# One exponential over two banks in the second attention layers, and a new order of the streams

## The diff under test

ACT takes one exponential over both banks of a pair, 128 x 1024, where it took two of 128 x 512. Its semaphore `e_ok` counts pairs in place of blocks, and the one instruction waits until both blocks of scores are there. In ACT's stream the two steps of a pair become one, and ORDER has other strings for PE, ACT, DVE and POOL (the one for SP is the same). Cut to its core; the strings of ORDER are shown by samples:

```diff
--- before.py
+++ after.py
@@ -363,7 +363,7 @@
         even_ok = signal("even_ok", 4)
         odd_ok = signal("odd_ok", 4)
         s_ps = signal("s_ps", BLOCKS)
-        e_ok = signal("e_ok", BLOCKS)
+        e_ok = signal("e_ok", BLOCKS // 2)
         seam_ps = signal("seam_ps", 1)
         seam_e = signal("seam_e", 1)
         seam_ok = signal("seam_ok", 1)
@@ -880,7 +880,7 @@
                 def scores(i):
                     pair = todo[i:i + 2]
                     if i >= 2:
-                        pe.wait_ge(e_ok.sem, e_ok.at(r, first(a) + i))
+                        pe.wait_ge(e_ok.sem, e_ok.at(r, (first(a) + i) // 2))
                     for k, (g, qt, kt) in enumerate(pair):
                         last = nc.tensor.matmul(ps[:, C0 + k, :], kT[heads_rows(g), g // 2, kt * P:(kt + 1) * P],
                                                 qT[heads_rows(g), g // 2, :, qt * P:(qt + 1) * P], start=True,
@@ -896,7 +896,7 @@
                     quad = todo[KV * n:KV * n + KV]
                     qt, kt = quad[0][1:]
                     seam = a == 1 and qt == 1
-                    pe.wait_ge(e_ok.sem, e_ok.at(r, first(a) + KV * n + KV))
+                    pe.wait_ge(e_ok.sem, e_ok.at(r, (first(a) + KV * n + KV) // 2))
                     if n == 1:
                         pe.wait_ge(o0_ok.sem, o0_ok.at(r, a + 1))
                     for g in range(KV):
@@ -1152,11 +1152,11 @@
                     yield
 
                 def exps(i):
-                    for i in range(i, min(i + 2, len(blocks(a)))):
-                        act.wait_ge(s_ps.sem, s_ps.at(r, first(a) + i + 1))
+                    if i < len(blocks(a)):
+                        act.wait_ge(s_ps.sem, s_ps.at(r, first(a) + i + 2))
                         if i >= PRS:
                             act.wait_ge(pv_ps.sem, pv_ps.at(r, (first(a) + i - PRS) // KV + 1))
-                        nc.scalar.activation(pr[:, i % PRS, :], ps[:, C0 + i % 2, :], ACT.Exp, scale=SCALE1)\
+                        nc.scalar.activation(pr[:, i % PRS:i % PRS + 2, :], ps[:, C0:C0 + 2, :], ACT.Exp, scale=SCALE1)\
                             .then_inc(e_ok.sem, 1)
                         yield
@@ -1597,43 +1597,43 @@
 ORDER = {
     "PE": (
...
-        "eeqqeqeeeqqqeqqeqeqqqqeeqeqqeeqqeeqqeqeeqqqeqeqqqqeeqeeeqeqqelqqlqqqqeqqqqqqeeqlqqqllqeleeqleqllelqq"
...
+        "qeeqqeeeeqqqeeqqqeeqqqqeeqeqqeeqqeeqqeqeqqqeeqqqqeqeqeeeqeqqelqqlqqqqeqqqqqqeelqqlqqlqeleeqleqqqllel"
...
     "ACT": (
...
-        "eqeeqqqqeqeleqlqqlqqeleqeelqleelleeqllelllellqllllqqqqlqqlqleeqlqleeeelleqlllqqeelleqllqleelleeeeeqe"
...
+        "eeqeqqqqeqeleqlqqleqlqeeelqlqeeleeqleqllelqqlqlqqlqqqlqeelqeleeqqlqeeqleeeeqqeelelqeqeleleeleeleelqq"
...
     "POOL": (
-        "eeeqeeleleqlelleleqlelleleqlelleleqlelleleqlelleleqlelllqlelllll"
+        "eeeqeelelqelelleleqlelleleqlelleleqlelleleqlelleleqlelllqlelllll"
     ),
```

More of the change, by code:

```diff
@@ L1599 @@
         "eeeeeeeeqeeqqeqqqqqqqqqqqqqeqeqqqqeqqqqqqqeqeqqqqqqqeqqqqqeqqqeqqqqqqqeqeeqqqeqqeqqqqeqqqqqqqqqqqqqe"
-        "eeqqeqeeeqqqeqqeqeqqqqeeqeqqeeqqeeqqeqeeqqqeqeqqqqeeqeeeqeqqelqqlqqqqeqqqqqqeeqlqqqllqeleeqleqllelqq"
-        "lllqqlqqqqllqqqlqlqeqqlqqlqqeqeeqllleleelqqlqeqqlleeleeleelqeqqeleeqeeqleqqeeqqqleqeqqqqlqqqqqeeqqle"
-        "qlleqqeqlqqqqqqqqqeqqqeeqqlqqllqqeleeqleqlellqqqlllqqlqqqqllqqqlqlqeqlqqqlqqeqeeqllleleelqqlqeqqllee"
-        "leeleelqeqqeleeqeeqleqqeeqqqleqeqqqqlqqqqqeeqqleqlleqqeqlqqqqqqqqqeqqqeeqqlqqllqqeleeqleqlellqqqlllq"
@@ L1604 @@
[L1604 to L1608, removed]
@@ L1609 @@
-        "eqqeleeqeeqleqqeeqqqleqeqqqqlqqqqqeeqqleqllqqqlqqqqqqqqqqqqqqqqqqlqqllqqqlqqlqqqllqlqqqllqlqqlqqqllq"
-        "lqllqleeelelleeleleleeleleeleeleelleeleleleelellllllllllllllllllllllllllllllllllllll"
+        "qeeqqeeeeqqqeeqqqeeqqqqeeqeqqeeqqeeqqeqeqqqeeqqqqeqeqeeeqeqqelqqlqqqqeqqqqqqeelqqlqqlqeleeqleqqqllel"
+        "qqqqllqlqqllqqlqqlqqqqleqlqlqqeeqqeqqqqeleeeeqqqeeqllelqqqeelqeleeleeleelqqeelllqqqqlqqqqqeqeqqelqle"
+        "qqqeqleqlelqqlqqqqqqqqqeqqeeqqqleleelqleqqqleqllqlqqqllqlqqqllqlqqlqqqlellqqeqeeqeeeqqeqleqqleqleqlq"
@@ new lines @@
+        "qelqqqqeeleeleeleeqeleelllqqqqqqlqqqqqeqeqqelqleqqqeqleqlelqqlqqqqqqqqqeqqeeqqqleleelqeleqqlqllqlqqq"
+        "qllqlqqqllqlqqqqqlelqllqeqeeqeeeqqqleqqlqleqqlqelqqqqeeleqeelleeleeleellqeeqqqqqlqqqqqeqeqqelqleqqqe"
+        "qleqlelqqlqqqqqqqqqeqqeeqqqleleelqeleqqlqllqlqqqqllqlqqqllqlqqqqqlelqllqeqeeqeeeqqqeleqqleqleqlqqelq"
+        "qqqeeleeleeleeqeleelllqqqqqqlqqqqqeqeqqelqleqqqeqleqlelqqlqqqqqqqqqeqqeeqqqleleelqleqqqleqllqlqqqllq"
+        "lqqqllqlqqlqqqlellqqeqeeqeeeqqeqleqqleqleqlqqelqqqqeeleeleeleeqeleelllqqqqqqlqqqqqeqeqqelqleqqqeqleq"
@@ L1611 @@
+        "lelqqlqqqqqqqqqeqqeeqqqleleelqeleqqlqllqlqqqqllqlqqqllqlqqqqqlelqllqeqeeqeeeqqqleqqlqleqqlqelqqqqeel"
+        "eqeelleeleeleellqeeqqqqqlqqqqqeqeqqelqleqqqeqlqllqqlqqqqqqqqqqqqqqqqqqlqllqqlqqlqqllqlqqllqlqqqlqllq"
+        "lqllqleeelelleeleeleleelleeleeleelleeleleleelellllllllllllllllllllllllllllllllllllll"
     ),
     "ACT": (
-        "eeeeeeeeeeeqeeqqqqqqeeqqqeeqeqeqqqeqeeqqqeqqeqqeeqqeeqeeqeqqeqqqqqqqeeqeeeeqeqeeeqqeqqeeqeqeeqqeeqee"
-        "eqeeqqqqeqeleqlqqlqqeleqeelqleelleeqllelllellqllllqqqqlqqlqleeqlqleeeelleqlllqqeelleqllqleelleeeeeqe"
@@ L1615 @@
[L1615 to L1619, removed]
@@ L1620 @@
-        "lelllqllllqqqqlqqlqleeqlqleeeelleqlllqqeelleqllqleelleeeeeqeqeeeeeqqqlqqqqqlqlllqqqqqlqlqlqqlqlqllqq"
-        "llqlllllqqllllqqqlqllleleeleleelellelleelleleelleeeellllllllllllllllllllllllllllllllllllllllllll"
+        "eeeeeeeeeeeqeeqqqqqqeeqqqeeqeqeqqqeqeeqqqeqqeqqeeqqeeqeeqeqqeqqqqqqqeeqeeqeeqeeeeqqeeqqeeqeqeeqqeeqe"
+        "eeqeqqqqeqeleqlqqleqlqeeelqlqeeleeqleqllelqqlqlqqlqqqlqeelqeleeqqlqeeqleeeeqqeelelqeqeleleeleeleelqq"
+        "qqqqqlqleqllelqqqeqqleqleeelqleeeelqleqlellqlqqllqqqlqleelqqeleeelqeqeeqeleqqelelqqelqeqeleeleeleeel"
@@ new lines @@
+        "qqqqqqqlqleqllelqqqeqqleqleeelqleeeelqelelqllqlqqllqqqlqeelqlqeeleeleqqqeeleqqleqlqelqeqeleeelleelee"
+        "eeqqqqqqqlqleqllelqqqeqqleqleeelqleeeelqelelqllqlqqllqqqlqeelqlqeeleeleqqeeqeleqqelelqqelqeqeleeleel"
+        "eeelqqqqqqqlqleqllelqqqeqqleqleeelqleeeelqleqlellqlqqllqqqlqleelqqleeeelqeqeeqeleqqelelqqelqeqeleele"
+        "eleeelqqqqqqqlqleqllelqqqeqqleqleeelqleeeelqelelqllqlqqllqqqlqeelqlqeeleeleqqqeeleqqleqlqelqeqeleeel"
+        "leeleeeeqqqqqqqlqlqlllqqqqqlqlqlqqlqlqlqlqlllqllqqqlqllleleeleleeleeleleelleeleeeellllllllllllllllll"
@@ L1622 @@
+        "llllllllllllllll"
     ),
     "DVE": (
[L1624 to L1633, removed]
+        "eeeeeqqeeeqeqeeqeqeqeqeeeqeqqqeeqqqqqqqqeqeqqqqqqqeqqqeqqeqqqeeqeqqeeqeqqeqeqeeeeqeqqqeeqqeeeqeqeeqe"
@@ new lines @@
+        "eqqeeeeqeeqqeeeeqqeqeeqeqqeqeqqeeeeqeqleqeqllqqlqlqqelqeleqqqeqqeeeqeeqqeleqlqqeqeqlleeqeqqlqleqlqlq"
+        "eqleeeeeqeqqeeleeeeqlqeeeqeeeeeeeelqqqlqqqeeqeqqlleleqeqqllllqeqqllqeqqlleqlleqqlelqeqqeeeqeeqqeeqlq"
+        "qleeqllqeeelleqlqqlqeeeqeqleeqeqleeqlqqeeeeqeeqeeeeeeeqeelqqqlqqqeeqeqqlleleqeqqllllqeqqllqeqqlleqll"
+        "eqqleleeqeqqeeqeqqeeqlqeqleqeqellellqlqqlqeeqeqleqeqleqelqqeeeqeeqeeeeqeeeeeeeleeqqqlqqqeeqeqqlleleq"
+        "eqqllllqeqqllqeqqlleqlleqqleleeqeqqeeqeqqeeqlqeqleqeqellelleqlqqlqeeeqeqleeqeqleeqlqqeeeeqeeqeeeeeee"
@@ L1634 @@
+        "qeelqqqlqqqeeqeqqlleleqeqqllllqeqqllqeqqlleqlleqqlelqeqqeeeqeeqqeeqlqqleeqllqeeelleqlqqlqeeeqeqleeqe"
+        "qleeqlqqeeeeqeeqeeeeeeeqeelqqqlqqqeeqeqqlleleqeqqllllqeqqllqeqqlleqlleqqleleeqeqqeeqeqqeeqlqeqleqeqe"
+        "llellqlqqlqeeqeqleqeqleqelqqeeeqeeqeeeeqeeeeeeeleeqqqlqqqeeqeqqlleleqeqqlllqlqqllqqqlqllqqlqqqllqqqq"
+        "qqqlqlllqlqllleeleeleeeeleeeeeeeeeeeeeleeleelleleeelllllllllllllllllllllllllllllllll"
     ),
     "POOL": (
-        "eeeqeeleleqlelleleqlelleleqlelleleqlelleleqlelleleqlelllqlelllll"
+        "eeeqeelelqelelleleqlelleleqlelleleqlelleleqlelleleqlelllqlelllll"
```

## The computation

```python
def sdpa(q, k, v, mask):
    scores = jnp.einsum('bhqd,bhkd->bhqk', q, k) / np.sqrt(HD).astype(np.float32)
    scores = jnp.where(mask, scores, jnp.float32(-1e+30))
    probs = jax.nn.softmax(scores, axis=-1)
    return jnp.einsum('bhqk,bhkd->bhqd', probs, v)
...
x = x + global_latent_attn(rmsnorm(x, norm1_w), ...)   # mask: i >= j
x = x + local_gqa_attn(rmsnorm(x, norm2_w), ...)       # mask: 0 <= i - j < WIN
x = _layernorm(x + _L1_attn_ref(x, ...), axis=-1)
x = _layernorm(x + _L1_ffn_ref(x, ...), axis=-1)
```

## The kernel as it stood

| what | value |
|---|---|
| three runs | 1116.34 us median, 1105.91 to 1117.71 |
| profiled execution, its own time | 1112.23 us |
| its span; granted clock of PE | 1110.5 us; 0.865 of full speed |
| PE busy | 914.2 us, 82% |
| DVE busy | 760.6 us, 68% |
| ACT busy | 569.6 us, 51% |
| the chain that ended last | PE 60%, DVE 19%, ACT 11%, issue 8% |
| 550 to 690 us: PE, DVE, ACT busy | 123.1, 109.4, 83.8 of 140 us |
| 970 to 1111 us: PE, DVE, ACT busy | 83.6, 67.7, 49.3 of 141 us |

### One profiled run, no edit

One profiled execution on the slowest core, in us unless ns is written; L12 is line 12 of the kernel. 1 busy time (PEld: TensorE's weight loads), 2 busy tenths in 40 slices (PEclk: granted clock), 3 DMA queues, 4 the chain that ended last, 5 costly groups with the idle time before them and its releaser, 6 DMA issues.

```text
span 1110.5 us, 18458 instructions
## 1 busy us (share of the span) xinstructions
PE 914.2 (82%) x6280; PEld 562.6 (51%) x6280; DVE 760.6 (68%) x2756; ACT 569.6 (51%) x1450; POOL 88.6 (8%) x132
## 2 busy tenths in 40 slices
PE   2569879888989798979988898979897999896544
PEld 1335557545755565555654575546545564454111
DVE  2274766778677977788678867796779774376233
ACT  1445443866357644855295626673576434551441
POOL 0110110101001100110010000110011000000000
PEclk9758869898989899889989998989988995887556
DMA  6020020010000200020002000010002000000000
GB/s 202 0 73 1 15 63 1 1 56 23 1 6 17 63 1 6 2 77 1 1 6 72 7 1 6 16 63 1 6 9 65 1 1 6 1 1 5 1 1 5
DMA packets 12500, 24.50 MB, mean 22 GB/s; under 512 B 4413, under 2 KB 9118, under 8 KB 10870
## 3 DMA queue, kind: packets, MB, share of 16 engines
q1 hardware_dynamic: 12406, 23.31, 6.9%
HBM read 22.12 MB, written 1.18 MB: 21 GB/s over the span
## 4 chain that ended last, share of the span: by engine, by line
PE 60%; DVE 19%; ACT 11%; issue 8%; SPq 1%; DVEq 0%; POOL 0%; DMA 0%; POOLq 0%; ACTq 0%
PE ps L692 6%; PE ps L791 5%; PE ps L811 5%; PE ps L792 4%; PE ps L605 4%; PE ps L704 3%; PE ps L903 3%; PE ps L892 3%; PE ps L739 3%; PE ps L710 2%; PE ps L885 2%; PE ps L726 2%; ACT pr L1159 2%; PE ps L589 1%; DVE rank_in L1263 1%
## 5 line engine op out<-in xcount | busy, mean ns | idle before, releaser
L1063 ACT ACTIVATE probs<-sc,neg_top 128x208 f32<-128x208 f32 (+1 forms) x128 | 56.8, 444 | 134.7 <-DVE neg_top L1366 134.5
L1159 ACT ACTIVATE pr<-ps 128x512 f32<-128x512 f32 x160 | 86.5, 594 | 38.8 <-PE ps L892 35.0
L1073 ACT ACTIVATE probsT<-ps 128x384 f32<-128x384 f32 x96 | 46.9, 489 | 86.0 <-PE ps L726 84.9
L1366 DVE CUSTOM_DVE_ANT_0 sc<-ps,cst 128x208 f32<-128x208 f32 (+1 forms) x128 | 43.9, 343 | 57.1 <-PE ps L710 42.4
L1109 ACT ACTIVATE th<-ps 128x256 f32<-128x256 f32 x112 | 42.8, 382 | 74.2 <-PE ps L792 73.9
L791 PE MATMUL ps<-xfT,w 128*128 128x256 f32 x224 | 76.1, 422 | 1.8 <-DVE hid L1423 1.3
L739 PE MATMUL ps<-probsT,lat_win 80*32 80x128 f32 (+1 forms) x256 | 56.9, 308 | 20.4 <-ACT probsT L1073 20.4
L1356 DVE TENSOR_TENSOR got<-ps,rank_turn 96x512 f32<-96x512 f32 x96 | 65.3, 680 | 8.8 <-PE ps L692 8.6
L792 PE MATMUL ps<-xfT,w 128*128 128x256 f32 x224 | 68.5, 388 | 0.0
L1422 DVE SCALAR_TENSOR_TENSOR th<-th,ps 128x256 f32<-128x256 f32 x112 | 47.0, 419 | 26.2 <-ACT th L1109 24.3
L522 POOL TENSOR_TENSOR rstd<-var_e,cst 128x2 f32<-128x2 f32 x32 | 22.1, 692 | 533.8 <-DVE var_e L1251 533.8
(11 more groups left out here) (266 smaller groups left out, 2078.1 us busy)
## 6 DMA issues: line engine op xcount, KB each, us to landing
hot_low<-idx_dram SPq DMA_DIRECT2D x8, 1024.0 KB, 4.9
hot_high<-idx_dram SPq DMA_DIRECT2D x8, 512.0 KB, 6.9
hot_first<-idx_dram SPq DMA_DIRECT2D x8, 384.0 KB, 3.1
w<-in_w SPq DMA_DIRECT2D x3, 896.0 KB
xa<-in_x SPq DMA_DIRECT2D x8, 128.0 KB, 2.6
out<-fin SPq DMA_DIRECT2D x8, 128.0 KB, 1.8
cst<-in_consts SPq DMA_DIRECT2D x1, 570.0 KB
wpj<-in_wpj SPq DMA_DIRECT2D x1, 352.0 KB
```

Of the source, the lines that this page charges most:

```text
L1063: nc.scalar.activation(probs[:, u % 2, 0:n], sc[:, u % 2, 0:n], ACT.Exp, bias=neg_top[:, u % 2:u % 2 + 1], scale=-1.0, accum_out=total[:, ...
L1159: nc.scalar.activation(pr[:, i % PRS, :], ps[:, C0 + i % 2, :], ACT.Exp, scale=SCALE1)\
```

## Timing with the edit

The edit cost 1.9% of the run time.

The kernel after takes 1130.51 us, the median of four runs (1128.03 to 1130.81), beside 1117.03 us of before, measured with it (1105.91 to 1118.1). The ratio of after to before is 1.0192, 95% interval 1.0143 to 1.0241: after is slower, and whether by less or more than 2% is unclear. Measured once more the two gave 1130.7 and 1111.7 us, ratio 1.0155 (1.0112 to 1.0198). Before scatters more than after: its 24 runs of this study lie between 1100.4 and 1118.1 us. So differences of a few microseconds are better read from stretches of the traces than from the times.

What follows compares the result with a forecast made beforehand. PE, busy 82% of the span, was taken as the bound; 5 us saved on ACT lay off the path, later exponentials added 3.8 us, and the remade order gave likeliest -2 us: 1118 us predicted, between 1102 and 1133.

Steps and rivals of the forecast that it cites:

- ACT is off the path, and merging saves about 0.06 us a pair, 5 us in all: ACT's exponentials: merging two that already overlap saves 0.06 us a pair, 5 us of ACT in all, worth little.
- The merged exponential must wait for both hiding matmuls: Pair's own loop: exponential waits for both matmuls, ending 0.46 us later in four drain pairs, 0.25 in eight others; 3.8 us.
- The remade order moves matmuls around waits: Order of all streams: shifts matmuls around waits either way; likeliest -2 us, as one ACT step blocks other streams less.
- The other side, 1104 us, by waits that close: PE's waits for probabilities (32.4 us) and exponentials (7.4): order closes some 14 us, giving 1104 us; faster by over 1%: 0.18.

## Afterwards

### Why the prediction was wrong

Forecast were 1118 us, in a range of 1102 to 1133, and a change within 1% as the likeliest case. The 1130.5 us lie in the range, but they are 13.5 us over the kernel before by the medians and 1.9% by the ratio, and a slowdown of over 1% had been given a chance of 0.24.

The main cause of the measured outcome is the new order of the streams, and not the merged exponential. With the new order and two exponentials of 128x512 the kernel took 1129.05 us beside 1107.01 of before, ratio 1.0216 (1.0158 to 1.0274), about as much as the kernel after. In the five middle rows (1 to 5, both traces cut at the same copies of ACT) the new order takes 611.7 us with either form, the old order 597.6 and 597.1 us. The merging is not free by the times: with the old order and the merged exponential the kernel took 1114.5 us (ratio 1.0066, 1.0023 to 1.011), or 1119.1 us (1.0127, 1.0069 to 1.0184) when the merged one stood at the place of the first of the two old ones. But in the new order it adds nothing that the times or the middle rows show.

- *ACT is off the path, and merging saves about 0.06 us a pair, 5 us in all.* Right. One of 128x1024 took 1023 ns against an estimate of 1.02 us, ACT's busy time in them fell by 4.7 us, and no row got shorter by it. The Trainium skill, "ScalarE: Activation LUTs", section "What ACT_TABLE_LOAD costs", gives 186 ns + 0.833 ns for each element of a partition where scale and bias are immediate, which would be 1039 ns, an estimate, and lets two in a row overlap by about 93 ns. The trace agrees within 2%, and shows 1.07 to 1.08 us for two of 594 ns, an overlap of 0.11 us: most of what a merged instruction saves (2 x 594 less 1023, 0.165 us) had been hidden already.
- *The merged exponential must wait for both hiding matmuls, and ends 0.46 us later in the drain, 0.25 us elsewhere; 3.8 us in all.* Right in kind; by the traces too large in size. In the drain it ended 0.36 us later a pair, and the drain took 1.7 us longer with the merged form in the new order and 1.6 us in the old. In the middle rows nothing of it showed: 611.7 us with and without it in the new order, 597.1 and 597.6 in the old. The 7.5 and 12.1 us by the times of the old order are more than the 3.8 us, and no trace shows where they lie.
- *The remade order moves matmuls around waits, likeliest -2 us.* This is the step that failed. The new order costs 14.1 us in the five middle rows. The forecast priced it only as waits that shrink or grow, and PE's time not busy did not grow but fell by 4.4 us in all. What grew was the time of the same 6280 matmuls, from 914.2 to 937.0 us, as 66 us more of the span ran at 1.2 GHz (366 us in place of 300, worked out from the mean clocks of 0.838 and 0.865).
- *The other side, 1104 us, by waits that close.* The two waits that it named, for normalised probabilities and for the exponentials, did shrink (32.4 to 17.3 and 7.4 to 5.6 us), and the kernel got slower. Others opened in their place, such as the second line here. Waits of PE in the kernel after, us in total, times, longest:

```profile
PE ps L723 <- DVE probs L1375: 17.3, 18, 2.1
...
PE ps L863 <- ACT k_terms L1136: 12.4, 3, 4.1
...
PE ps L885 <- ACT pr L1159: 5.6, 5, 1.1
```

How the order lowers the clock is seen at one place in three of the five middle rows (1, 2 and 5). Timeline of PE in the kernel after, row 5:

```profile
825.67 0.42 PE L742 MATMUL ps<-probsT 128*32 128x32 f32 x8
830.21 0.58 PE L863 MATMUL ps<-ident_b,k_terms 128*128 128x128 bf16 x4 [4.12 <-ACT k_terms L1136]
```

PE's queue has the turning of the query and key terms next and waits 4.1 us for ACT and DVE to make them; before, the longest such stretch in a middle row was 3.1 us. At 827.8 us, within this stretch, the granted clock fell to 0.50 and stayed there for 10.2 us, until 838.0 us. The windows of the kernel after around it show it; a line has the stretch and its length in us, the busy time and instructions of PE, PEld, DVE, ACT and POOL, PE's granted clock (1.00 or 0.50 at an instant), DMA share and GB/s:

```profile
826.10:827.80 1.70, 0.00 (x0) 0.00 (x0) 1.56 (x5) 1.69 (x3) 0.00 (x0) 0.99 0.00 0
827.80:838.00 10.20, 7.19 (x44) 5.79 (x46) 8.21 (x35) 8.04 (x24) 3.39 (x5) 0.50 0.00 0
838.00:845.00 7.00, 7.00 (x63) 3.56 (x64) 4.63 (x20) 5.89 (x10) 0.00 (x0) 1.00 0.02 4
```

In the second line PE is idle for the first 2.4 us and runs at the half clock for the rest. A middle row had 13.7 to 18.7 us at the half clock before, and 23.9 to 30.7 us after.

Rows 3 and 4 have the 30.7 us, and this place does not explain them: their wait for the terms is only 1.0 us. There the clock fell earlier, at 571.8 and 694.6 us, for 20.5 us, after less than 1 us of idle time in the 7 us ahead. Windows of the kernel after around 571.8 us, in the same columns:

```profile
564.80:571.80 7.00, 6.15 (x52) 3.60 (x51) 6.38 (x30) 4.75 (x13) 0.95 (x2) 1.00 0.00 1
571.80:592.20 20.40, 18.21 (x103) 11.13 (x101) 15.70 (x58) 16.89 (x39) 3.81 (x6) 0.50 0.03 8
```

What in the new order sets off these two falls stays open.

That the clock, and not only its company, takes the time is shown in two rows by matmuls whose result nobody reads, put where PE sat idle: where this raised the clock of a row from 0.90 and 0.87 to 0.96, the row fell from 121.9 and 122.7 to 119.9 us, near the 119.0 and 119.7 of before (one profiled execution of each kernel; by the times the filled kernel took 1123.9 us beside 1130.7, with intervals that overlap). Executions of the kernel before have time and clock together too, which alone would prove nothing: one with a span of 1098.6 us had a mean clock of 0.887, one with 1112.9 us had 0.864. With unused matmuls in all rows the kernel took 1135.0 us at a mean clock of 0.900: its middle rows took 607.0 us in place of 611.7, but the rest took 6.4 us more, where the extra matmuls had no idle time to go into. So the mean clock by itself is no measure of time. The middle rows lost 1.1 to 4.3 us each. How that divides between clock and waits where the clock was not held has not been settled, nor what else the merging in the old order costs beside the 1.6 us of the drain.

The Trainium skill, "TensorE: Matmul & The Clock Gate", section "What's actually happening", says that "the default state is throttled, and activity releases the throttle". By this a stretch without work is paid twice, as a wait and as slow matmuls after it. Three of the five middle rows agree: 4.1 us idle, and from within it 10.2 us at 0.50. In rows 3 and 4 the clock fell although PE had been busy for 6 of the 7 us ahead. The same page, section "Terms", puts the penalty at half of the time spent at half clock; for the 66 us more this would be 33 us, an estimate, where PE's busy time grew by 22.8 and the span by 18.4 us. The measured numbers decide: about a third of it was lost. Part of the time at the half clock costs no matmul anything, as in the stretch shown, where PE is idle for 3.0 of its 10.2 us.

### What to carry to other kernels

When a change remakes the order of queues on a kernel that PE bounds, compare PE's busy time at an equal number of matmuls first: if it grows, look at where the granted clock falls, and at what PE did ahead of that, an idle stretch or not, before any wait is counted. And before two instructions are merged to save a fixed cost, read from the timeline whether they overlap already, and what the merged one must wait for that the first of them did not.

### What the runs showed of the hardware

The half clock did not last in proportion to the idle time. At 200 to 205 us PE waits in both kernels for 2.1 us, for the probabilities. The clock was then at 0.50 for 6.8 us in the kernel before and for 17.1 us in the kernel after, though PE was without idle time in either stretch. Windows of before, then of after (us and length, busy time and instructions of PE, PEld, DVE, ACT and POOL, PE's granted clock, DMA share, GB/s):

```profile
202.70:206.50 3.80, 1.72 (x18) 1.14 (x19) 2.52 (x7) 3.74 (x6) 0.00 (x0) 1.00 0.00 0
206.50:213.30 6.80, 6.80 (x43) 4.28 (x42) 5.81 (x31) 4.58 (x21) 0.00 (x0) 0.50 0.01 2
```

```profile
200.50:203.10 2.60, 0.51 (x4) 0.34 (x5) 2.50 (x7) 2.56 (x5) 0.00 (x0) 1.00 0.00 0
203.10:220.20 17.10, 17.10 (x102) 10.19 (x101) 11.71 (x47) 11.77 (x33) 3.35 (x5) 0.50 0.00 1
```

What let the clock return sooner in one than in the other the traces do not say. In rows 3 and 4 of the kernel after it fell for 20.5 us with less than 1 us of idle time in the 7 us ahead. Among PE's work there were many matmuls on tiles of 32 rows or columns (L710, L726 and L742), but the kernel before did those too, at 553 to 560 us of row 3, and there the clock held at 1.00 through them; what set the falls off is not shown. An order that looks dense to a count of busy time can still lose the clock.
